# A two-layer graph kernel: setup reordered around the layer norm, and the Q table made ahead of P and stored by quads

## The edit

In setup, x is loaded in two pieces and each edge array has a semaphore of its own. The layer norm stands ahead of the edge tables on VectorE. Four of the five doubled edge fields and the integer casts go to ScalarE, the division of the source index by 25 to GpSimd. GpSimd also takes over the two memsets of VectorE and the clearing of the ranks, and primes the loop semaphores after all of it. The test that made the bucket of an empty edge place -1 is left out, and empty places get sources spread over the nodes in place of 0.

Ahead of L1's groups, Q is made before P on TensorE, ScalarE and VectorE. Q is stored quad by quad, in fourteen transfers in place of two. The first broadcast row of source slots is loaded as soon as the squares are read, the destination row after the norm; VectorE makes the first spread one-hots ahead of Q's parts. The first pair of destination one-hots and the remainder of Q have places of their own in the arena.

```diff
 # buffers
+        RQ = carve(NB * HID, parts=PN).rearrange("p (b h) -> p b h", h=HID)
+        OT0 = [carve(NB * NS // 2, parts=HR) for _ in range(2)]
-            (A[0:HR, :, :].rearrange("p b f -> p (b f)"), aggTw[0:HR, 0:NB * NS // 2]),
+            OT0,
 # sync
-            sp.dma_start(x_sb[:, :, :], x.rearrange("(p b) f -> p b f", b=NB)).then_inc(x_in, 16)
-            for t, d in ((dstI, dst_t), (srcI, src_t), (wT[:, :], w_t)):
-                sp.dma_start(t, d[:, :]).then_inc(edges_in, 16)
+            for d, s in by_sixteens(x_sb, x.rearrange("(p b) f -> p b f", b=NB)):
+                sp.dma_start(d, s).then_inc(x_in, 16)
+            sp.dma_start(srcI, src_t[:, :]).then_inc(src_in, 16)
+            sp.dma_start(dstI, dst_t[:, :]).then_inc(dst_in, 16)
+            sp.dma_start(wT[:, :], w_t[:, :]).then_inc(w_in, 16)
...
-            sp.wait_ge(norm_in, 3)
             with sp.If(fast == 1):
-                load_rows(0)
+                sp.wait_ge(squares_read, 1)
+                load_sources(0)
+                sp.wait_ge(norm_in, 2)
+                load_destinations(0)
...
-                sp.wait_ge(q3_set, len(QUADS))
-                for d, s in by_sixteens(q_d[0:N, :].rearrange("(p b) f -> p (b f)", b=NB),
-                                        Q3.rearrange("p b c f -> p (b c f)")):
-                    sp.dma_start(d, s).then_inc(q_stored, 16)
-                sp.wait_ge(q_stored, 32)
+                for c, bs in enumerate(QUADS):
+                    sp.wait_ge(q3_set, c + 1)
+                    b = slice(bs[0], bs[-1] + 1)
+                    for d, s in by_sixteens(q_d[0:N, :].rearrange("(p b) f -> p b f", b=NB)[:, b, :]
+                                            .rearrange("p b f -> p (b f)"),
+                                            Q3[:, b, :, :].rearrange("p b c h -> p (b c h)")):
+                        sp.dma_start(d, s).then_inc(q_stored, 16)
+                sp.wait_ge(q_stored, 32 * len(QUADS))
 # gpsimd, ahead of the loop that primes the semaphores
+            pool.memset(HT[F:F + 1, :, :], 1.0).then_inc(consts_set, 1)
+            pool.memset(ZQ[:, :], 0.0).then_inc(consts_set, 1)
+            pool.wait_ge(src_cast, 1)
+            pool.tensor_scalar(u[1], u[0], -float(NB // 2), 1.0 / NB, ALU.add, ALU.mult).then_inc(src_step, 1)
+            pool.tensor_scalar(u[1], u[1], WHOLE, None, ALU.add).then_inc(src_step, 1)
+            pool.tensor_scalar(u[1], u[1], WHOLE, None, ALU.subtract).then_inc(src_step, 1)
+            pool.tensor_scalar(u[2], u[1], float(NB), None, ALU.mult).then_inc(src_step, 1)
+            pool.tensor_tensor(u[0], u[0], u[2], ALU.subtract).then_inc(src_set, 1)
+            pool.memset(rankT, 0.0).then_inc(consts_set, 1)
 # scalar, setup
+            sc.wait_ge(src_in, 16)
+            nc.scalar.activation(u[0], srcI, ACT.Copy).then_inc(src_cast, 1)
+            sc.wait_ge(dst_in, 16)
+            nc.scalar.activation(dstT[:, :], dstI, ACT.Copy).then_inc(dst_set, 1)
+            sc.wait_ge(w_in, 16)
+            nc.scalar.activation(fieldT[:, :, 2, :], twice(wT[:, :]), ACT.Copy).then_inc(w_first, 1)
             answer(ACT.Sqrt)
-            sc.wait_ge(primed, 1)
+            square(C[:, :, :], A[:, :, :])
             sc.wait_ge(consts_set, 15)
             copy_ht(0)
+            sc.wait_ge(rest_set, 1)
+            nc.scalar.activation(fieldT[:, :, 3, :], twice(u[3]), ACT.Copy).then_inc(w_second, 1)
+            sc.wait_ge(src_set, 1)
+            nc.scalar.activation(fieldT[:, :, 0, :], twice(u[1]), ACT.Copy).then_inc(fields_set, 1)
+            sc.wait_ge(off_set, 1)
+            nc.scalar.activation(fieldT[:, :, 1, :], twice(offT[:, :]), ACT.Copy, bias=1.0).then_inc(fields_set, 1)
             answer(ACT.Sqrt)
 # vector, setup (its old table steps between the constants and the norm are gone)
+            ve.wait_ge(x_in, 32)
+            layer_norm(A[:, :, :], x_sb[:, :, :])
+            ve.sem_inc(norm_in, 1)
+            ask_square()
+            ve.wait_ge(w_first, 1)
+            ve.tensor_tensor(u[3], wT[:, :], fieldT[:, :, 2, 0], ALU.subtract).then_inc(rest_set, 1)
+            ve.wait_ge(src_set, 1)
+            link(ve.tensor_copy(bktT, twice(u[0])))
...
+            squares_ready()
+            link(ve.tensor_reduce(row(SS), C[:, :, :], X, ALU.add))
+            clamp_scale(row(S), row(SS))
+            ve.wait_ge(w_second, 1)
+            tt(fieldT[:, :, 4, :], twice(u[3]), fieldT[:, :, 3, :], ALU.subtract)
 # scalar, tables of L1
+                for c in range(len(QUADS) + 1):
+                    if c < len(QUADS):
+                        sc.wait_ge(p_ps, c + 1)
+                        nc.scalar.activation(quad(PQ, c), pq_ps[c], ACT.Copy).then_inc(p_set, 1)
+                        sc.wait_ge(p_set, c + 1)
+                        nc.scalar.activation(quad(P3, c)[:, :, 0, :], quad(PQ, c), ACT.Copy).then_inc(p_first, 1)
+                    if c:
+                        sc.wait_ge(p_rest, c)
+                        nc.scalar.activation(quad(P3, c - 1)[:, :, 1, :], quad(RP, c - 1), ACT.Copy)\
+                            .then_inc(p_second, 1)
 # vector, tables of L1: the loop over Q stands first, then one over P of the same form
+                spread_onehots(0, 0)
+                for c in range(len(QUADS) + 1):
+                    if c < len(QUADS):
+                        ve.wait_ge(q_first, c + 1)
+                        ve.tensor_tensor(quad(RQ, c), pq_ps[c], quad(Q3, c)[:, :, 0, :], ALU.subtract)\
+                            .then_inc(q_read, 1)
+                    if c:
+                        ve.wait_ge(q_second, c)
+                        ve.tensor_tensor(quad(Q3, c - 1)[:, :, 2, :], quad(RQ, c - 1), quad(Q3, c - 1)[:, :, 1, :],
+                                         ALU.subtract).then_inc(q3_set, 1)
 # tensor, setup: the sum of the flags and the wait for the primed semaphores stand behind the first product
             pe.wait_ge(norm_in, 1)
-            mm(PS[:, 3072:3073], ones[:, :], flag[:, 0:1], start=True, stop=True).then_inc(base_ps, 1)
             transposes()
             pe.wait_ge(weights_in, 16 * 9)
             product(w0_sb[:, :], True).then_inc(mu_ps, 1)
+            pe.wait_ge(flag_set, 1)
+            mm(PS[:, 3072:3073], ones[:, :], flag[:, 0:1], start=True, stop=True).then_inc(base_ps, 1)
+            pe.wait_ge(primed, 1)
```

More of the change, by code:

```diff
@@ L37 @@
 OWN = 2048.0
+WHOLE = 12582912.0
 assert OWN >= GE
@@ L179, in gnn_kernel @@
         Q3 = carve(NB * 3 * HID // 2, bf16, PN).rearrange("p (b c h) -> p b c h", c=3, h=HID)
-        RQ = carve(NB * HID, parts=PN).rearrange("p (b h) -> p b h", h=HID)
-        assert at[0] <= end - NB * HID
         at[0] = end - NB * HID
@@ L216, in gnn_kernel @@
         sums_ps = [PS[0:PN, o:o + NB * F].rearrange("p (b f) -> p b f", b=NB) for o in (2048, 2048 - F)]
-        edges_in, x_in, weights_in = sem("edges_in"), sem("x_in"), sem("weights_in")
+        x_in, dst_in, src_in, w_in, weights_in = (sem(n) for n in ("x_in", "dst_in", "src_in", "w_in", "weights_in"))
+        dst_set, src_cast, src_step, src_set = (sem(n) for n in ("dst_set", "src_cast", "src_step", "src_set"))
+        off_set, w_first, rest_set, w_second, fields_set = (sem(n) for n in (
+            "off_set", "w_first", "rest_set", "w_second", "fields_set"))
+        flag_set = sem("flag_set")
         consts_set = sem("consts_set")
@@ L235, in gnn_kernel @@
         self_ps, self_set = sem("self_ps"), sem("self_set")
+        squares_read = sem("squares_read")
         fin_ps, fin_set, out_stored = sem("fin_ps"), sem("fin_set"), sem("out_stored")
@@ L330, in _, with by_sixteens @@
         def _(sp):
-            sp.dma_start(x_sb[:, :, :], x.rearrange("(p b) f -> p b f", b=NB)).then_inc(x_in, 16)
-            for t, d in ((dstI, dst_t), (srcI, src_t), (wT[:, :], w_t)):
-                sp.dma_start(t, d[:, :]).then_inc(edges_in, 16)
+            def by_sixteens(dest, source):
+                return [(dest[ps], source[ps]) for ps in (slice(0, 112), slice(112, PN))]
+            for d, s in by_sixteens(x_sb, x.rearrange("(p b) f -> p b f", b=NB)):
[3 more added lines that the diff above has]
+            sp.dma_start(wT[:, :], w_t[:, :]).then_inc(w_in, 16)
             sp.dma_start(yb[:, 0, :], b0.partition_broadcast(128)).then_inc(weights_in, 16)
@@ L390, in _, with load_sources @@
                         second_groups(sp, load_blocks)
-            def by_sixteens(dest, source):
-                return [(dest[ps], source[ps]) for ps in (slice(0, 112), slice(112, PN))]
-            def load_rows(g):
+            def load_sources(g):
                 row = slot_d[bass.ds(g, 1), :].rearrange("g s -> (g s)")
@@ L398, in load_rows, with load_destinations @@
                 sp.dma_start(src_bc, row[0:NB * NS].partition_broadcast(128)).then_inc(bc_in, 16)
+            def load_destinations(g):
+                row = slot_d[bass.ds(g, 1), :].rearrange("g s -> (g s)")
                 sp.wait_ge(s_spread_set, nth(g - 1))
```

(120 more changed lines are left out.)

## The computation

```python
h = relu(layernorm(x))
x = x + L0(h)                      # two hyperbolic layers on 64 features
h = relu(layernorm(x))
x = x + L1(h)

# L0, each of two layers:
h = hyp_linear(h, W, b)            # tanh/artanh scales of row norms around h @ W.T
xt = logmap0(h)
agg = segment_sum(xt[src] * w[:, None], dst)
h = act(proj(expmap0(agg)))        # act: relu between the log and exp maps

# L1, with self loops appended to the edges:
e = relu(concat([h[src], h[dst]]) @ W1 + b1) @ W2 + b2
out = segment_sum(e, dst) / counts
```

## The kernel as it stood

| what | us |
|---|---|
| time, median of three | 1323.97 |
| the profiled execution | 1323.02 |
| its span | 1321.3 |
| TensorE matmul busy | 1126.4 (85%) |
| VectorE busy | 888.8 (67%) |
| ScalarE busy | 620.4 (47%) |
| GpSimd busy | 10.8 (1%) |

### Its profile

One profiled execution on the slowest core, in us unless ns is written; L12 is line 12 of the kernel. 1 busy time (PEld: TensorE's weight loads), 2 busy tenths in 40 slices (PEclk: granted clock), 3 DMA queues, 4 the chain that ended last, 5 costly groups with the idle time before them and its releaser, 6 DMA issues.

```text
span 1321.3 us, 56695 instructions
## 1 busy us (share of the span) xinstructions
PE 1126.4 (85%) x23735; PEld 1047.7 (79%) x23735; DVE 888.8 (67%) x1218; ACT 620.4 (47%) x1784; POOL 10.8 (1%) x20
## 2 busy tenths in 40 slices
PE   0228999988888888469997769999999999999998
PEld 0217877777777777368996569999999999999997
DVE  5879999999999998464555735554444554444552
ACT  0127888888888887300001633333333333333331
POOL 1000000000000000100000000000000000000000
PEclk9958999999999999779997779999999999999999
DMA  2002222222222222459980164444544444444440
GB/s 73 1 0 88 113 113 113 113 113 113 113 113 113 113 113 112 171 201 360 365 336 1 57 207 151 145 149 159 164 153 145 145 145 156 164 161 146 145 145 25
DMA packets 46842, 182.07 MB, mean 138 GB/s; under 512 B 20418, under 2 KB 20619, under 8 KB 46674
## 3 DMA queue, kind: packets, MB, share of 16 engines
q1 hardware_dynamic: 46798, 181.46, 38.3%
HBM read 130.49 MB, written 50.95 MB: 137 GB/s over the span
## 4 chain that ended last, share of the span: by engine, by line
PE 57%; DVE 26%; ACT 7%; issue 6%; DVEq 3%; DMA 2%; SPq 0%; ACTq 0%
PE PS L1370 17%; PE PS L1383 13%; PE PS L1372 11%; PE PS L1252 7%; DVE arena L915 5%; ACT arena L555 4%; DVE arena L878 3%; DVE arena L892 3%; DVE arena L900 3%; PE PS L1237 3%; PE PS L1280 2%; DVEq L322 1%; DVE arena L887 1%; DMA wT<-in_weight 1%; PE PS L1328 1%
## 5 line engine op out<-in xcount | busy, mean ns | idle before, releaser
L1370 PE MATMUL PS<-arena 125*128 125x128 bf16 x3825 | 366.9, 219 | 14.0 <-DMA arena<-q_table 13.5
L646 ACT ACTIVATE arena<-PS 128x512 f32<-128x512 f32 (+1 forms) x357 | 191.4, 551 | 347.0 <-PE PS L1372 347.0
L1370 PEld LDWEIGHTS PS<-arena 125*128 125x128 bf16 x3825 | 266.4, 97 | 18.2 <-issue 14.4
L1135 DVE TENSOR_TENSOR arena<-ramp,slot_dst 128x1800 f32<-128x1800 f32 x51 | 103.7, 2033 | 262.5 <-PE PS L1383 262.5
L1252 PE MATMUL PS<-arena,A 125*64 125x72 f32 x5100 | 189.8, 229 | 61.5 <-DVE aggTw L926 32.8
L1252 PEld LDWEIGHTS PS<-arena,A 125*64 125x64 f32 x5100 | 174.8, 138 | 71.9 <-DVE A L783 27.0
L555 ACT ACTIVATE arena<-arena 128x72 bf16<-128x72 bf16 x918 | 230.5, 343 | 1.5 <-DVE arena L900 1.5
L1372 PE MATMUL PS<-arena,HTw 108*128 108x128 bf16 x1250 | 173.0, 219 | 0.0
L1383 PE MATMUL PS<-arena 128*64 128x72 f32 x5100 | 170.6, 227 | 0.4 <-DVE RT L1146 0.4
L1383 PEld LDWEIGHTS PS<-arena 128*64 128x64 f32 x5100 | 163.1, 137 | 5.8 <-DVE RT L1146 0.6
L1372 PE MATMUL PS<-arena,A 108*128 108x128 bf16 x650 | 144.6, 222 | 0.0
(11 more groups left out here) (182 smaller groups left out, 1205.7 us busy)
## 6 DMA issues: line engine op xcount, KB each, us to landing
adjacency<-arena SPq DMA_DIRECT2D x51, 900.0 KB, 3.6
arena<-adjacency SPq DMA_DIRECT2D x51, 900.0 KB, 5.9
Bw<-slot_rows SPq DMA_DIRECT2D x51, 800.0 KB, 4.3
Cw<-slot_rows SPq DMA_DIRECT2D x51, 700.0 KB, 5.0
arena<-q_table SPq DMA_DIRECT2D x153, 18.0 KB
q_table<-arena SPq DMA_DIRECT2D x1, 2100.0 KB
slot_rows<-slot_row SPq DMA_DIRECT2D x52, 13.0 KB
x_sb<-in_x SPq DMA_DIRECT2D x1, 781.2 KB
```

The costliest lines, as they stand in the source:

```text
L646: nc.scalar.activation(Hs[k][:, bs[0]:bs[-1] + 1, :], ts_ps[(k + q) % 2][:, 0:len(bs), :], ACT.Relu)\
L1135: nc.vector.tensor_tensor(Os[k], ramp[:, 1:1 + W].unsqueeze(1).broadcast_to([128, NB, W]), slot_dst[:, bass.ds(g, 1), :].rearrange("p g b ...
L1370: mm(ps, OTs[k][:, b, :], P3[:, b, part, :], start=(part == 0), stop=False)
```

## On the chip

The kernel now needs 2.9% less time.

The kernel takes 1285.91 us after the change (1284.26 to 1287.57, four runs) against 1323.53 us before (1322.1 to 1326.18, four runs). The ratio is 0.9714, with a 95% interval from 0.9693 to 0.9734: faster by 37.6 us. The prediction was 1292, in a range from 1285 to 1300.

The account below looks back on a forecast made before the run. The prediction took setup to be bound by VectorE, the path between the layers to move to ScalarE, and the 51 groups to be bound by TensorE. Sum: 1323.97 - 25 - 7 = 1292 us, range 1285 to 1300.

Parts of the forecast that it names:

- the sum's two parts: Savings taken from 1323.97 us: 25 us in setup and 7 us between the layers, giving 1292 us.
- Setup: In setup, the norm starts when x lands, near 8 us; the linear step starts near 39.5, 25 us earlier.
- the terms given for it: In setup: x 8; norm 10.3, wait 2; edge work 7; squares' sum, scale 4; last field, flags 2.5; bias norms 5.3 us.
- the norm's root: In setup, the norm's square root queues behind ScalarE's three casts, the last needing weights at 16: about 2 us waiting.
- GpSimd's five steps: In setup, five GpSimd steps of about 1 us each, hidden behind the norm.
- VectorE being disturbed: In setup, a named risk: small stores or GpSimd's steps could disturb VectorE by a few us.
- Ahead of L1: Between the layers, Q first hides its store, ScalarE sets the path, TensorE awaits self relus until about 764.5: 7 us gained.
- Q first and stored by quads: Between the layers, with this order and cutting, Q's store should end near 752, far ahead of need.
- The 51 groups: The stages of the 51 groups are bound by TensorE and keep their time.
- Slower: In setup, GpSimd's five dependent steps take 10 us each, linear step waits until 80: 1332 us; chance of slower 0.02.

## Afterwards

### Why the prediction held, and which terms were off

The main cause of the measured gain is the setup: the layer norm starts at 7.5 us instead of 43.8, in front of the edge tables, and much of the work on those tables is off VectorE, so that the first linear step starts 27.3 us earlier. With the new setup alone the kernel took 1294.51 us, 28.5 less than before; with the new order of the tables ahead of L1 alone it took 1315.1, 7.9 less. Together they make 36.4 of the 37.6 us that were measured. The direction, the sum's two parts and the range (1285 to 1300) held; the time lay 6 us below the forecast of 1292, near the lower end of the range. By the profiled executions, whose spans differ by 38.8 us where 32 were forecast, the gap is 2.3 us in setup, 0.8 ahead of L1 and 3.6 in the layers and the groups.

**Setup: 25 us forecast, 27.3 found in the trace.** The forecast let VectorE start on x near 8 us and reach the linear step at 39.5. It started at 7.46 and reached it at 38.15. From the 65.48 of before, 39.5 is 26 us and not 25, and the terms given for it (8, then 10.3 and 2 for the norm, 7, 4, 2.5 and 5.3) add to 39.1; so about 1 us of the gap is arithmetic and not mechanism. Three things lie behind the gain. With the edge tables computed by VectorE again, the linear step came 11.9 us later. With the norm behind the edge tables, and ScalarE's field copies ahead of the norm's root, it came 12.8 us later, because VectorE then idled 10.8 us for ScalarE and GpSimd ahead of the norm and 4.0 for ScalarE behind it. With x loaded in one transfer it came 4.95 us later. These overlap: they add to 29.7 us, more than the 27.3 of the whole.

**The three terms inside it that were wrong, and partly cancelled.**
- The forecast had the weights land at 16 us and so the norm's root wait 2 us behind ScalarE's cast of them. They landed at 10.0, the cast ended at 11.8, and the root was asked for at 16.3: no wait. The forecast had treated the loads as a fixed volume at the old rate, 2.1 MB in 14 us, and had not seen that the old tail from 10 to 16 us ran with 0.32 of the engines busy. This is the step that failed: cutting x in two gave 5 us of its own in setup, and the kernel took 1292.24 us with x whole against 1285.91. That x was there near 8 us as forecast was luck: the reason given, its bytes at the old rate, holds as well for the kernel with x whole, and there the norm could start only at 12.15.
- GpSimd's five steps were to take about 1 us each. They took 0.90, 4.00, 2.34, 2.33 and 2.00 us, from 8.87 to 20.78. VectorE did not wait for their result, for which it came at 22.3. But that margin of 1.5 us is the length by which VectorE's own step before it, the remainder of the weights, was drawn out beside GpSimd's last step; without that the margin would have been under 0.1 us, an estimate from these rows.
- The sum had no term for VectorE being disturbed, though the forecast named it as a risk of a few us. The norm took 11.5 us in place of 10.3, and the remainder of the weights 3.16 in place of 1.67. That cost 2.7 us.

**Ahead of L1: 7 us forecast, 7.8 found.** It was said that Q first would take the store off the path, that ScalarE would set the pace, and that TensorE would wait for its relus. Counted from the start of the transposes, the forecast had Q (the table by destination) done after 15.5 us, P (by source) after 26 and TensorE's start after 32.5; measured were 15.2, 26.2 and 31.9. The reason given for it was half right: it named "Q first and stored by quads" as one. With Q stored whole after its last quad the kernel took 1286.69 us, and TensorE still waited for the relus and not for the window. So the quads are of no account. That leaves the order as the cause, by the traces: before, 7.4 us passed between the end of the relus and TensorE's start, for the store and the window behind it, and with Q first there is no such wait. The slot rows and one-hots that come earlier were not taken back alone.

**The 51 groups were to keep their time, and the two layers had no term.** The trace shows 3.6 us less in these two stretches. It is not owed to the change as far as the runs show. From the first spread matmul to the end, where 2.2 us of it lie, the time goes with how long TensorE stayed at its lower clock (0.50 granted) after the wait for the tables. In the kernels before and with x whole that was 6.0 and 5.9 us, and the stretch took 549.5 and 548.6. With the edge tables on VectorE and with the tables ahead of L1 alone it was 4.8 and 4.1, and 548.4 and 548.3. In the other four it was 2.8 to 3.4, and 547.2 to 547.6; the whole change is one of them, with 3.0. Three us less at half the clock are worth some 1.5 us, an estimate from these figures. The length does not follow the order of the tables: the new setup with the old order had 2.8, the new order with x whole 5.9. What sets it stays open. From the linear step to the end of the second layer the kernel before took 634.7 us and the kernel after 633.3, but the kernels with parts of the change took 633.6 to 637.5, in no order that was found. These are one profiled execution each, and the whole time of one kernel moves by as much from run to run (1284.26 to 1287.57 us after the change).

**Slower** had a chance of 0.02, for GpSimd steps of 10 us each. The slowest took 4.00.

### What to carry to other kernels

When an engine is the bottleneck of a setup, look first for the time it spends waiting for the first byte, and put there the work whose data comes first, even if its result is wanted no earlier: here the layer norm filled 10.8 us of waits for other engines. Count a load not by its bytes alone but by how many engines carry it to its end: a DMA share of 0.32 in the tail of a load was worth 5 us. Where a table goes through memory, make it first and let the other table's work hide the round trip; cutting the store finer is worth something only if the store is still on the path. And look at what an engine that helps does to the one that it helps: here VectorE's steps took 2.7 us longer beside GpSimd's.

### What the runs showed of the hardware

**The transfer of 125 rows left most engines idle at its end.** The share of the 16 DMA engines from 10 to 16 us was 0.32 before and 0.31 in the kernel with x whole, against 0.02 with x cut into 112 and 13 rows. The last packet of x ended at 11.7 us before, 11.4 with x whole and 6.0 with x cut, by the trace's records of the transfers. The norm began at 12.15 instead of 7.46, and with x cut it was VectorE that was late and no longer x. The Trainium skill, "DMA: Bandwidth & Descriptors", section "Why a DMA increments its semaphore by 16 and not by 1", says that a transfer of this kind is spread over the largest number of engines up to 16 that divides its outer sizes, for example 10 for 100 partitions. By that rule 125 rows go to 5 engines and 112 to 16. The trace agrees: 5 of 16 is 0.31.

**VectorE and GpSimd slowed each other, but not always by the whole length of the other's step.** The timeline of the kernel after:

```profile
4.55 2.74 DVE L756 TENSOR_SCALAR halfp<-halfp 128x1 f32<-128x1 f32 x2
4.56 2.70 POOL L490 MEMSET HTw<- 1x3125 f32 x1
...
8.87 0.90 POOL L496 TENSOR_SCALAR arena<-arena 128x848 f32<-128x848 f32 x1 [1.14 <-ACT arena L616]
...
9.84 1.82 DVE L753 TENSOR_TENSOR A<-x_sb,rows 125x1600 f32<-125x1600 f32 x1
...
9.85 4.00 POOL L498 TENSOR_SCALAR arena<-arena 128x848 f32<-128x848 f32 x1
...
11.70 2.39 DVE L753 TENSOR_TENSOR Cw<-A 125x1600 f32<-125x1600 f32 x1
...
18.78 2.00 POOL L504 TENSOR_TENSOR arena<-arena 128x848 f32<-128x848 f32 x1
...
19.18 3.16 DVE L870 TENSOR_TENSOR arena<-wT,arena 128x848 f32<-128x848 f32 x1 [0.25 <-DVE A L784]
```

Two steps over one column, 0.36 us together in the kernel before, took 2.74 beside GpSimd's memset, and the second of them ended with it. The remainder of the weights, 1.67 us before, took 3.16: it ended 1.56 us after GpSimd's step, nearly its whole length, so it stood still for most of the time in which the two overlapped. The product into Cw, 1.83 us before, took 2.39 and ended 0.24 us after GpSimd's step, so it cannot have waited for it throughout. The Trainium skill, "SBUF — State Buffer", section "Who interferes with whom", says that the two engines share a pair of ports as an exclusive lock, and that a VectorE instruction with two inputs in SBUF contends over it with a GpSimd instruction that reads SBUF. The row on the remainder of the weights agrees with a lock; the row on Cw shows the contention, but 0.56 us of delay in 2.15 us of overlap is no lock for the whole of the other's step, and there the measurement decides.

**GpSimd's step with two operations was faster than with one.** Over the same 848 columns the step with two operations (add, then multiply) took 0.90 us, those with one 2.33 and 2.34. In the kernel with the norm behind the edge tables one of the latter ran from 15.63 to 17.96 us, 2.33 us, while VectorE stood idle, so that the difference is not contention. Why it is so was not tried. Spans on GpSimd are rough in a profile.
